# A transformer block on one core: gelu remainders all on GpSimd, row maxima and the x loads, stores and statistics placed elsewhere

## What was changed

In the MLP, GpSimd makes the gelu remainders of all 18 steps; its other work there moves into that loop. Steps 0 to 8 get 12 row maxima and steps 9 to 17 get 24, instead of 9 and 27. `mrow` sends each of the three parts as soon as that part is written. The store of a batch's second half, and the load of the residual's x, are issued after the first `mrow` of the next attention stage. The x for the layer norm of batch b+2 is loaded in the MLP stage of batch b, after `mrow(b + 1, 0)` and the store of the first half, and its statistics are made at steps 13 to 16 of that stage; those of batch 1 are made in part 0 of batch 0. The multiplication of the MLP's output by the gate is done tile by tile. Some late row maxima change their unit.

```diff
-        LATE_IN_UNIT = [2, 1, 1, 2, 2, 2, 1, 1] + [2, 2, 2, 2, 1, 1, 2, 2] + [1, 1]
+        LATE_IN_UNIT = [2, 1, 1, 2, 2, 2, 1, 1] + [2, 2, 2, 2, 1, 2, 1, 1] + [2, 1]
-        IN_STEP = [1, 2, 1, 1, 1, 0, 1, 1, 1] + [3] * FM
+        IN_STEP = [1, 2, 1, 1, 2, 1, 1, 2, 1] + [3, 3, 2, 2, 2, 3, 3, 3, 3]
-        SLOT_OF = {0: (1,), 1: (0, 1), 4: (2,)}
+        SLOT_OF = {0: (1,), 4: (1, 2)}
...
         def mrow(sp, b, p):
-            sp.wait_ge(mstep, 3 * (NG * b + p + 1))
-            h0 = p % 2 * 2 * G
-            for q in range(HT):
-                t0 = (p // 2 * HT + q) * P
-                for j in range(3):
+            i, h0 = NG * b + p, p % 2 * 2 * G
+            for j in range(3):
+                if j == 0:
+                    sp.wait_ge(m0, i + 1)
+                else:
+                    sp.wait_ge(mstep, 3 * i + j + 1)
+                for q in range(HT):
+                    t0 = (p // 2 * HT + q) * P
                     sp.dma_start(QS[MROW + j:MROW + j + 1, h0:h0 + 2 * G, t0:t0 + P],
                                  mr[q * 2 * G:(q + 1) * 2 * G, p % 2, j, :]).then_inc(d_mrow[p % 2], 16)
...
+        def load_xs(sp, b):
+            sp.wait_ge(t1, 3 * b)
+            if b > 1:
+                sp.wait_ge(t2, 4 * (b - 1))
+            sp.wait_ge(v_init, 1)
+            sp.dma_start(xs[:, :, 0:C], x[b].rearrange("(t p) c -> p t c", p=P)).then_inc(d_x, 16)
+
+        def store(sp, b, q):
+            sp.wait_ge(yt, 2 * b + q + 1)
+            sp.wait_ge(v_init, 1)
+            sp.dma_start(out[b, q * 2 * P:(q + 1) * 2 * P, :].rearrange("(t p) c -> p t c", p=P),
+                         x1[:, 2 * q:2 * q + 2, :]).then_inc(d_out, 16)
+
         def body(sp, b, more):
             mrow(sp, b, 1)
-            if more:
-                sp.wait_ge(yd, 2 * b + 1)
-                sp.wait_ge(t1, 3 * b + 3)
-                sp.wait_ge(v_init, 1)
-                sp.dma_start(xs[:, :, 0:C], x[b + 1].rearrange("(t p) c -> p t c", p=P)).then_inc(d_x, 16)
+            if b > 0:
+                store(sp, b - 1, 1)
+                sp.wait_ge(d_out, 16 * 2 * b)
+                load_x1(sp, b)
             for g in (2, 3):
                 mrow(sp, b, g)
             if more:
                 front(sp, b + 1)
                 mrow(sp, b + 1, 0)
-            for i in range(2):
...
+            store(sp, b, 0)
+            if b + 2 < B:
+                load_xs(sp, b + 2)
             if more:
+                sp.wait_ge(yd, 2 * b + 4)
                 load_gate(sp, b + 1)
-                sp.wait_ge(d_out, 16 * 2 * (b + 1))
-                sp.wait_ge(v_init, 1)
-                load_x1(sp, b + 1)
...
         def add_mlp(b, q):
-            dve.wait_ge(f2, STEPS * b + FM * (q + 1))
...
-            dve.tensor_tensor(tmp[:, :, :], BB[q][:, :, 0:C], gate[:, 1, :].unsqueeze(1).to_broadcast([P, HT, C]),
-                              ALU.mult).then_inc(yd, 1)
+            for t in range(HT):
+                if t == 0:
+                    dve.wait_ge(f2t, 2 * b + q + 1)
+                else:
+                    dve.wait_ge(f2, STEPS * b + FM * (q + 1))
+                dve.tensor_tensor(tmp[:, t, :], BB[q][:, t, 0:C], gate[:, 1, :], ALU.mult).then_inc((ydt, yd)[t], 1)
...
         def dve_body(b, more):
-                    if b > 0 and (p, u) == (0, 3):
+                    if b > 0 and (p, u) == (0, 6):
                         add_scaled(b - 1, 1)
+                    if b == 0 and (p, u) in ((0, 6), (0, 7)):
+                        dve.wait_ge(d_x, 16 * 2)
+                        for t in range(u % 2 * HT, u % 2 * HT + HT):
+                            stats(1, t, xs, ln1s)
+                    if b == 0 and (p, u) == (1, 2):
+                        aggregate_first(1)
+                    if more and (p, u) in ((1, 6), (1, 7)):
+                        normed_tiles(b + 1, 0, xs, g_rs1, xn1, tiles_of(u % 2), b + 2)
                     if more and (p, u) == (2, 0):
-                        normed(b + 1, 0, xs, g_rs1, xn1, slice(0, TT), b + 2)
-                    if more and (p, u) == (1, 4):
-                        dve.wait_ge(d_x, 16 * (b + 2))
-                        for t in range(TT):
-                            stats(b + 1, t, xs, ln1s)
-                    if more and (p, u) == (1, 5):
-                        aggregate_first(b + 1)
+                        repeat_rest(b + 1, 0, xn1, slice(0, TT))
...
             for k in range(STEPS):
-                for h, n in maxima[0:behind[0]]:
+                for h, n in maxima:
                     maximum(b + 1, h, n)
                 if k == 6:
                     split_mlp(b, 1, more)
-                if k < FM:
-                    dve.wait_ge(gl, 2 * STEPS * b + 2 * k + 3)
-                    if k >= NG:
-                        dve.wait_ge(f2, STEPS * b + k - NG + 1)
-                    dve.tensor_tensor(oL[:, k % NG, :], FQ[:, k % 2, 0:HL], oH[:, k % NG, :].bitcast(f32),
-                                      ALU.subtract).then_inc(gs, 1)
-                for h, n in maxima[behind[0]:behind[1]]:
-                    maximum(b + 1, h, n)
...
+                if b + 2 < B and FM + 4 <= k < FM + 4 + TT:
+                    dve.wait_ge(d_x, 16 * (b + 3))
+                    stats(b + 2, k - FM - 4, xs, ln1s)
             add_mlp(b, 1)
+            if b + 2 < B:
+                aggregate_first(b + 2)
...
         def gp_body(b, more):
             gp.tensor_tensor(gb[:, :, :], gate[:, :, :], biasB[:, 0:2, :], ALU.mult).then_inc(g_gb, 1)
+            if more:
+                inverse_std(0, ln1v, b + 2, g_rs1, slice(0, TT))
+            max_rest(b, 2)
...
-            max_rest(b, 2)
-            if more:
-                inverse_std(0, ln1v, b + 2, g_rs1, slice(0, TT))
             max_rest(b, 3)
...
-            inverse_std(1, ln2v, 2 * b + 2, g_rs2, tiles_of(1))
-            low_mlp(b, 1)
-            for k in range(FM, STEPS):
+            for k in range(STEPS):
+                if k == 3:
+                    inverse_std(1, ln2v, 2 * b + 2, g_rs2, tiles_of(1))
+                if k == 6:
+                    low_mlp(b, 1)
                 gp.wait_ge(gl, 2 * STEPS * b + 2 * k + 3)
-                gp.wait_ge(f2, STEPS * b + k - NG + 1)
+                if k >= NG:
+                    gp.wait_ge(f2, STEPS * b + k - NG + 1)
                 gp.tensor_tensor(oL[:, k % NG, :], FQ[:, k % 2, 0:HL], oH[:, k % NG, :].bitcast(f32),
-                                 ALU.subtract).then_inc(gsp, 1)
+                                 ALU.subtract).then_inc(gs, 1)
                 if k in (FM, FM + 3):
                     add_bias(b, (k - FM) // 3)
                 if more and k == ROWS_AT + 1:
                     max_rest(b + 1, 0)
```

More of the change, by code:

```diff
@@ L153, in build @@
             "pe_c", "pe_bias", "pe_ada", "pe_adat", "pe_gate", "pe_bv"))
-        t1, qk, vv, p1, mt, p2, av, den, ot, pj, t2, f1, f2 = (sem(n) for n in (
-            "t1", "qk", "vv", "p1", "mt", "p2", "av", "den", "ot", "pj", "t2", "f1", "f2"))
+        t1, qk, vv, p1, mt, p2, av, den, ot, pj, t2, f1, f2, f2t = (sem(n) for n in (
+            "t1", "qk", "vv", "p1", "mt", "p2", "av", "den", "ot", "pj", "t2", "f1", "f2", "f2t"))
         a_silu, t1f, t2f, qkf, ex, osd, gl = (sem(n) for n in ("a_silu", "t1f", "t2f", "qkf", "ex", "osd", "gl"))
@@ L165, in build @@
         ln1s, ln1v, ln2s, ln2v, xn1, xn2 = (sem(n) for n in ("ln1s", "ln1v", "ln2s", "ln2v", "xn1", "xn2"))
-        h1h, h1r, h2h, h2r, qr, q2, vf, mxd, mread, mstep, om, onh, onl, oxr, pjt, pjx, gs, yt, yd, gsp = (sem(n) for n in (
+        h1h, h1r, h2h, h2r, qr, q2, vf, mxd, mread, mstep, om, onh, onl, oxr, pjt, pjx, gs, yt, yd, ydt = (sem(n) for n in (
             "h1h", "h1r", "h2h", "h2r", "qr", "q2", "vf", "mxd", "mread", "mstep", "om", "onh", "onl", "oxr", "pjt", "pjx",
-            "gs", "yt", "yd", "gsp"))
+            "gs", "yt", "yd", "ydt"))
         g_init, g_rs1, g_rs2, h1l, h2l, q3, g_gb, g_x1, g_x2, g_wp, g_w1, g_wq = (sem(n) for n in (
@@ L297, in body @@
                 mrow(sp, b + 1, 0)
-            for i in range(2):
-                sp.wait_ge(yt, 2 * b + i + 1)
-                sp.wait_ge(v_init, 1)
-                sp.dma_start(out[b, i * 2 * P:(i + 1) * 2 * P, :].rearrange("(t p) c -> p t c", p=P),
-                             x1[:, 2 * i:2 * i + 2, :]).then_inc(d_out, 16)
+            store(sp, b, 0)
+            if b + 2 < B:
+                load_xs(sp, b + 2)
             if more:
+                sp.wait_ge(yd, 2 * b + 4)
                 load_gate(sp, b + 1)
-                sp.wait_ge(d_out, 16 * 2 * (b + 1))
-                sp.wait_ge(v_init, 1)
-                load_x1(sp, b + 1)
         @block.sync
@@ L357, in _ @@
             load_x1(sp, 0)
+            load_xs(sp, 1)
             for b in range(B - 1):
@@ L360, in _ @@
             body(sp, B - 1, False)
+            store(sp, B - 1, 1)
             sp.wait_ge(d_out, 16 * 2 * B)
@@ L642, in low_written @@
         def low_written(b, k):
```

(26 more changed lines are left out.)

## The program it belongs to

```python
ada = silu(c) @ W_ada + b_ada
shift_msa, scale_msa, gate_msa, shift_mlp, scale_mlp, gate_mlp = split(ada, 6)
h = layernorm(x) * (1 + scale_msa) + shift_msa
x = x + gate_msa * attention(h, W_qkv, b_qkv, W_proj, b_proj)   # softmax(q k^T * scale) v, 16 heads of 18
h = layernorm(x) * (1 + scale_mlp) + shift_mlp
mlp = gelu(h @ W_fc1 + b_fc1, approximate=True) @ W_fc2 + b_fc2
x = x + gate_mlp * mlp
```

## The kernel as it stood

| what | value |
|---|---|
| median of three runs | 487.81 us |
| the profiled execution: its own time, its span in the trace | 487.09 us, 485.3 us |
| TensorE matmul busy | 430.5 us (89%) |
| VectorE, ScalarE, GpSimd busy | 333.6, 258.3, 137.6 us |
| row maximum on VectorE, 128x512 (L1009) | 212 of 687 ns |
| gelu remainder on GpSimd, 128x256 (L1333) | 36 of 734 ns |
| load of x for the layer norm, 576 KB (`xs<-in_x`) | 3.9 us from issue to landing |
| load of x for the residual, 576 KB (`x<-in_x`) | 4.6 us from issue to landing |
| store, 288 KB (`out<-x`) | 2.2 us from issue to landing |

### Profiler output for the unedited kernel

How to read it: one execution, slowest core, us unless ns; L and a number is a source line. 1 busy time by engine, 2 the same in 40 slices (tenths; PEclk the granted TensorE clock), 3 DMA queues, 4 the chain that set the end, 5 groups by cost and what they waited for, 6 DMA issues and landing times.

```text
span 485.3 us, 8976 instructions
## 1 busy us (share of the span) xinstructions
PE 430.5 (89%) x3365; PEld 305.4 (63%) x3365; DVE 333.6 (69%) x647; ACT 258.3 (53%) x426; POOL 137.6 (28%) x163
## 2 busy tenths in 40 slices
PE   1986488889999997899999997999999997987996
PEld 0455014456699883466699873467799863555996
DVE  3896687776578876775678875866688884545631
ACT  1121015777745355687745365696744365776553
POOL 1456012222311623231311614132302524001143
PEclk9997657999999999899999998999999998999999
DMA  8975640101356004101554005002553012000000
GB/s 236 245 241 168 154 116 13 51 1 34 100 159 152 1 27 110 40 2 34 140 147 122 2 27 147 2 2 65 155 144 80 3 57 67 3 3 1 1 24 26
DMA packets 35904, 37.66 MB, mean 78 GB/s; under 512 B 4602, under 2 KB 34001, under 8 KB 35861
## 3 DMA queue, kind: packets, MB, share of 16 engines
q1 hardware_dynamic: 35861, 37.08, 28.2%
HBM read 27.37 MB, written 9.45 MB: 76 GB/s over the span
## 4 chain that ended last, share of the span: by engine, by line
PE 59%; DVE 18%; DMA 7%; SPq 6%; issue 5%; POOL 2%; ACT 2%; POOLq 0%; DVEq 0%; ACTq 0%
PE B L688 10%; PE Cb L481 8%; PE A L435 8%; PE B L465 7%; DVE mx L1009 5%; PE A L369 5%; SPq L231 3%; PE Db L665 3%; PE Cb L665 3%; DMA QS<-mr 2%; PE Db L669 2%; PE Cb L669 2%; DMA out<-x 1%; PE B L543 1%; DMA Pr<-in_w_ada 1%
## 5 line engine op out<-in xcount | busy, mean ns | idle before, releaser
L1009 DVE TENSOR_REDUCE mx<-A 128x1 f32<-128x512 f32 x212 | 137.3, 687 | 42.3 <-PE A L435 42.2
L799 ACT ACTIVATE Pr<-B 128x1024 f32<-128x1024 f32 x128 | 128.1, 1022 | 69.4 <-PE B L465 68.8
L465 PE MATMUL B<-QS,KS 111*128 111x256 bf16 x512 | 78.7, 279 | 11.3 <-DMA QS<-mr 10.0
L435 PE MATMUL A<-KS,QS 108*128 108x512 bf16 x212 | 82.3, 395 | 6.2 <-DVE mx L1009 3.8
L465 PEld LDWEIGHTS B<-QS,KS 111*128 111x128 bf16 x512 | 47.0, 99 | 40.4 <-issue 12.1
L481 PE MATMUL Cb<-Pr,V 128*32 128x256 f32 x1024 | 71.0, 396 | 0.0
L688 PE MATMUL B<-W2H,oH 128*128 128x288 f32 x144 | 53.7, 373 | 0.2 <-POOL oL L1333 0.2
L481 PEld LDWEIGHTS Cb<-Pr,V 128*32 128x32 f32 x1024 | 27.3, 111 | 27.0 <-issue 12.8
L1288 POOL TENSOR_TENSOR qk<-FQ,qk 126x512 bf16<-126x512 f32 (+1 forms) x20 | 25.9, 1297 | 60.0 <-DVE qk L1002 56.8
L688 PE MATMUL B<-W2H,oL 128*128 128x288 f32 x144 | 42.5, 295 | 0.0
L688 PE MATMUL B<-W2L,oH 128*128 128x288 f32 x144 | 42.4, 295 | 0.0
(11 more groups left out here) (208 smaller groups left out, 895.6 us busy)
## 6 DMA issues: line engine op xcount, KB each, us to landing
QS<-qk_scratch SPq DMA_DIRECT2D x96, 72.0 KB
KS<-qk_scratch SPq DMA_DIRECT2D x96, 72.0 KB
qk_scratch<-qk SPq DMA_DIRECT2D x16, 378.0 KB
xs<-in_x SPq DMA_DIRECT2D x4, 576.0 KB, 3.9
x<-in_x SPq DMA_DIRECT2D x4, 576.0 KB, 4.6
out<-x SPq DMA_DIRECT2D x8, 288.0 KB, 2.2
QS<-mr SPq DMA_DIRECT2D x96, 2.0 KB
Pr<-in_w_ada SPq DMA_DIRECT2D x6, 216.0 KB, 5.5
```

The lines of the kernel that those rows point to most:

```text
L435: pe.matmul((A[n % 2] if bank is None else bank)[:, :], QS[0:QROWS, h, qb * P:(qb + 1) * P], KS[0:QROWS, h, :], start=True, stop=True).the ...
L465: i = pe.matmul(BB[u % 2][:, j // 2, half_of(j % 2)], KS[0:MROW + 3, g * G + j, kb * P:(kb + 1) * P], QS[0:MROW + 3, g * G + j, half_of(p ...
L799: act.activation(Pr[:, u % 4, :, :], BB[u % 2][:, :, :], ACT.Exp, scale=SCALE).then_inc(ex, 1)
L1009: dve.tensor_reduce(mx[:, g % 2, column(n):column(n) + 1], (A[n % 2] if bank is None else bank)[:, :], AX, ALU.max, negate=True).then_inc( ...
```

## Expected

TensorE was taken to bound the kernel wherever nothing holds it up, with its matmul work unchanged, so only waits could change. The terms summed as 487.8 - 10 - 4 - 1 + 20 = 493 us, range 485 to 499.

## On the chip

The edit cost 1.4% of the run time.

The changed kernel took 495.14 us (median of four runs, 493.53 to 496.0) beside 487.92 us of the kernel before on the same chip: a ratio of 1.0141, with a 95% interval from 1.0102 to 1.0181. It is slower by 7.2 us, and 493 us with a range of 485 to 499 had been predicted. The profiled execution took 496.0 us, with a span of 494.2 us.

The account below looks back on a forecast made before the run.

Parts of the forecast that it names:

- A new wait in the MLP of batches 0 and 1: MLP second half, step 13: VectorE waits for late x of batch b+2; TensorE idles 8.3 us, then runs slow: +20 us.
- The waits for the row-maximum copies: After the prologue, TensorE's five waits for DMAs putting row maxima into QS: 10.0 us gone, about 4 us more of slow matmuls.
- Moving remainders to GpSimd and three maxima between the halves: MLP steps: gelu remainders on GpSimd (0.73 us of a 2.3 us step) and three moved maxima cost and bring almost nothing.
- Removed statistics and the split gating: Statistics taken out and gating split: together a gain of about 1 us.
- The strongest way to the other side: MLP: x lands when VectorE asks, or row buffers absorb its lateness; only the gain is left, 474 us; faster given 0.18.

## Review

### Why the prediction was right, and which of its terms were mis-sized

The changed kernel is 7.2 us slower (495.14 us against 487.92 us, ratio 1.0141, interval 1.0102 to 1.0181). **The main cause is one load in the wrong place of a queue that works in order: x of the batch after next is issued behind the last copies of the row maxima and a store, and VectorE asks for it 4.9 us before it is even issued.** In the trace the last copies stand behind a row part that GpSimd writes at 171.28, and x is issued at 174.58; issued ahead of them it leaves at 150.74. VectorE idles 8.77 us at step 13 of the 18 steps of batch 0's MLP, TensorE waits 8.1 us there and 8.2 us in batch 1 for the PSUM bank that VectorE would have freed, and the granted clock is 0.54 for the 3.7 us behind the first wait. With that load alone issued before the copies, the statistics unmoved, the changed kernel took 475.95 us: 19.2 us less. The Trainium skill, "DMA: Bandwidth & Descriptors", Rules for kernel authors, advises to issue a DMA early, compute, and wait on its semaphore late. The changed kernel waits for x before it has issued it. The two runs agree with the page: 495.14 us so, and 475.95 us with the load issued early.

Point by point:

- *A new wait in the MLP of batches 0 and 1, 8.3 us each and 1.7 us of slow matmuls behind it, +20 us in all: right.* Measured: the two stages are 58.86 and 58.81 us, against 48.99 us each with the load moved, so 9.9 and 9.8 us, 19.7 us together. Of each, 8.1 and 8.2 us are the wait, and TensorE's matmuls in the first of the two stages take 1.7 us more (49.07 us against 47.35 us). The forecast had x land at 177.5 and it landed at 178.5, but the bank was also needed later, at 171.46 and not at 170.04. Its own times, with the statistic and the maximum behind the landing (1.1 us in the trace), make the wait 8.6 us and not 8.3.
- *The waits for the row-maximum copies, 10.0 us, and 4 us of slow matmuls behind them, are won: right, and nearly to size.* With the new order of the queue alone on the kernel before, it took 475.2 us, against 488.79 us of that kernel; three attention stages are shorter by 4.2, 3.9 and 5.1 us, 13.1 us in all. Of these TensorE's idle time is 8.2 us and its busy time 4.9 us. In batch 1 the copies start 6.9 us into the stage in place of 10.2 us, because the second store and the residual load, which waits until it has landed, no longer stand before them, and because the first pair no longer waits for the third row part. How much each of the two gives was not run.
- *Moving remainders to GpSimd and three maxima between the halves costs almost nothing: right for the remainders, wrong for the maxima.* The remainders alone on GpSimd left the MLP stage at 47.3 us (487.9 us beside 487.64 us, one run each). The maxima alone lengthened each of three stages by 1.6 us, 1.0 us of it in one wait for a row maximum; that kernel took 491.19 us in one run, 3.6 us more than the kernel before. The failed step was to judge by the totals of a half, in which VectorE had room, and not by the one step in which VectorE has been held up by the layer norm and has two banks to catch up with. The term was 0 in the prediction and is about 5 us over three MLP stages (1.7 us each with both moves). That the one step makes it is read from the trace and was not run by itself.
- *Removed statistics and the split gating give about 1 us: too small.* The attention stages of the changed kernel with x loaded early are 66.94, 54.01, 54.01 and 45.50 us, against 68.27, 55.33, 55.01 and 45.83 us with the queue's new order alone: 4.0 us in all. Which of the statistics, the late maxima's places and the tile-wise gating gives them was not tried.

Together: -13 + 20 + 5 - 4 = +8 us, for 7.2 us measured. The total came out within 2.1 us of the forecast partly because the last two errors, +5 and -3 us, have opposite signs; that much of it is luck.

The strongest way to the other side had been that x lands in time, or that the row buffers absorb its lateness, and only the gain is left, at 474 us. The kernel in which x does land in time took 475.95 us, so the size was nearly right, with the same two errors in it. The order of the queue ruled out that x lands in time, and the two banks absorbed little: VectorE stopped at 169.72 and TensorE at 171.46.

### What to carry to other kernels

When a load and its first reader are both moved, place the two on their own queues' timelines and read what stands in front of the load; a DMA behind others of the same queue that wait for a semaphore is issued no earlier than the last of those waits, however long its buffer has been free. In these traces x left at 174.58 behind the waiting copies and at 150.74 ahead of them. Here one load moved by two lines was worth 19 us. When small work is moved between steps, look at the step in which its engine is already late, not at the half's total.

### What the runs showed of the hardware

A TensorE wait as short as 2.74 us was followed by a lower granted clock. In the kernel before, sixteen value matmuls took 1.94 us behind it, and 1.07 us in the kernel without the wait. The stretch of the kernel before behind that wait, in the same form as the stretches above, with the granted clock third from the end:

```profile
193.10:197.60 4.50, 4.37 (x29) 1.75 (x30) 1.98 (x3) 2.20 (x3) 1.55 (x1) 0.69 0.45 133
```

A clock of 0.69 over 4.5 us is a loss of some 1.4 us. Behind the wait of 8.1 us, 0.54 over 3.7 us is a loss of some 1.7 us. Both are estimates from these figures: a wait three times as long lost little more. So cutting the many short waits paid more than their length tells. In the attention stages of batches 1 to 3 the kernel before waited 8.9 us for the copies, and without these waits the three stages were 13.1 us shorter.
